# Cross-attention kernel, setup reordered: context turned ahead of Wk, Wv and Wo loaded from ScalarE's queue

**Profile.** One profiled execution on the slowest core, in us unless ns is written; L12 is line 12 of the kernel. 1 busy time (PEld: TensorE's weight loads), 2 busy tenths in 40 slices (PEclk: granted clock), 3 DMA queues, 4 the chain that ended last, 5 costly groups with the idle time before them and its releaser, 6 DMA issues.

```text
span 461.1 us, 7524 instructions
## 1 busy us (share of the span) xinstructions
PE 438.9 (95%) x3038; PEld 399.9 (87%) x3038; DVE 341.0 (74%) x625; ACT 248.9 (54%) x424; POOL 136.0 (30%) x67
## 2 busy tenths in 40 slices
PE   3999999999999999999999999999999998998587
PEld 2988899999999999889999998899998887978387
DVE  2358776877686777767898779988988997769740
ACT  3265655665565555655675666456755655351721
POOL 1507200503050005032603053536033153366320
PEclk9999999999999999999999999999999999999599
DMA  7161110110001002100110021001000005480000
GB/s 211 60 158 10 58 31 11 13 68 17 13 18 62 19 11 32 50 17 13 19 62 19 11 32 49 17 15 12 2 19 11 13 0 109 120 246 1 1 0 21
DMA packets 15111, 19.05 MB, mean 41 GB/s; under 512 B 3955, under 2 KB 10883, under 8 KB 15077
## 3 DMA queue, kind: packets, MB, share of 16 engines
q1 hardware_dynamic: 14788, 17.53, 15.5%
q10 hardware_dynamic: 288, 1.05, 0.7%
HBM read 18.32 MB, written 0.26 MB: 40 GB/s over the span
## 4 chain that ended last, share of the span: by engine, by line
PE 81%; DVE 9%; ACT 7%; DMA 2%; POOL 1%; issue 1%; ACTq 0%
PE turned L615 15%; PE scores L603 8%; PE acc L637 8%; PE acc L635 8%; PE acc L636 8%; PE scores L605 7%; PE scores L604 7%; PE misc L547 3%; PE misc L652 3%; PE scores L926 3%; DVE small L1218 2%; PE misc L541 2%; PE misc L677 2%; DVE pT_l L1228 2%; DMA wk_sb<-in_L_xattn_Wk_dram 2%; ACT prob L989 2%
## 5 line engine op out<-in xcount | busy, mean ns | idle before, releaser
L982 ACT CAST pT_h<-turned 125x512 fp32r<-125x512 f32 x168 | 94.9, 589 | 122.5 <-PE turned L615 121.8
L1228 DVE TENSOR_TENSOR pT_l<-turned,pT_h 125x512 fp32r<-125x512 f32 x168 | 112.2, 686 | 59.5 <-ACT pT_h L982 58.8
L1218 DVE TENSOR_REDUCE small<-scores 128x1 f32<-128x500 f32 x168 | 109.2, 674 | 10.6 <-PE scores L605 10.5
L615 PE MATMUL turned<-ident,prob 128*125 128x128 f32 x672 | 94.7, 276 | 2.9 <-DVE pT_l L1228 2.6
L615 PEld LDWEIGHTS turned<-ident,prob 128*125 128x125 f32 x672 | 87.5, 187 | 10.6 <-DVE pT_l L1228 4.3
L635 PE MATMUL acc<-pT_h,ctx_nh 125*128 125x256 f32 (+1 forms) x288 | 94.6, 329 | 0.0
L989 ACT ACTIVATE prob<-scores,small 128x1500 f32<-128x1500 f32 x56 | 84.9, 1516 | 14.9 <-DVE small L1221 14.9
L637 PE MATMUL acc<-pT_h,ctx_nl 125*128 125x256 f32 (+1 forms) x288 | 86.5, 300 | 0.0
L636 PE MATMUL acc<-pT_l,ctx_nh 125*128 125x256 f32 (+1 forms) x288 | 86.3, 300 | 0.0
L603 PE MATMUL scores<-ctx_th,qk_h 128*128 128x500 f32 x168 | 68.8, 409 | 0.4
L605 PE MATMUL scores<-ctx_th,qk_l 128*128 128x500 f32 x168 | 65.6, 390 | 0.0
(11 more groups left out here) (166 smaller groups left out, 556.4 us busy)
## 6 DMA issues: line engine op xcount, KB each, us to landing
ctx_raw<-in_ctx_dram SPq DMA_DIRECT2D x7, 750.0 KB
rbc<-rden_row SPq DMA_DIRECT2D x15, 128.0 KB, 3.1
rbc<-rden_row SPq DMA_DIRECT2D x8, 192.0 KB, 3.1
eb<-in_L_ffn_expert_b_dram SPq DMA_DIRECT2D x4, 256.0 KB, 5.8
ctx_raw<-in_ctx_dram SPq DMA_DIRECT2D x3, 250.0 KB
wq_sb<-in_L_xattn_Wq_dram ACTq DMA_DIRECT2D x1, 512.0 KB, 5.1
wk_sb<-in_L_xattn_Wk_dram ACTq DMA_DIRECT2D x1, 512.0 KB, 8.6
wv_sb<-in_L_xattn_Wv_dram SPq DMA_DIRECT2D x1, 512.0 KB, 9.3
```

The lines of the kernel that those rows point to most:

```text
L615: last = tr(turned[0:CK, m, 128 * c:128 * c + 128], prob[u][:, CK * j:CK * j + CK], ident[:, :])
L982: nc.scalar.copy(pT_h[0:CK, PLACES[g // NT % 2][t], CPB * k:CPB * k + CPB, :], turned[0:CK, (KB * u + k) % 2, :].rearrange("p (c r) -> p c ...
L1218: m = v.tensor_reduce(bankmax[:, u, k:k + 1], scores[:, k, 0:KW], AX.X, ALU.max)
L1228: v.tensor_tensor(pT_l[0:CK, place, dst, :], turned[0:CK, (KB * u + k) % 2, :].rearrange("p (c r) -> p c r", c=CPB), pT_h[0:CK, place, dst ...
```

**Starting point.**

| | us |
|---|---|
| median of 3 runs | 462.74 |
| lowest, highest | 457.74, 463.01 |
| the profiled execution, its own time | 463.01 |
| its span in the trace | 461.1 |
| TensorE busy (PE) | 438.9 (95%) |
| VectorE busy (DVE) | 341.0 (74%) |
| ScalarE busy (ACT) | 248.9 (54%) |
| GpSimd busy (POOL) | 136.0 (30%) |
| first matmul of the scores in the chain of waits | 23.95 |

**Reference program.**

```python
q = (layernorm(x) @ Wq).reshape(B, N, 16, 64)
k = (context @ Wk).reshape(B, M, 16, 64)
v = (context @ Wv).reshape(B, M, 16, 64)
attn = softmax(einsum('bihd,bjhd->bhij', q, k) / 8)
x = x + einsum('bhij,bjhd->bihd', attn, v).reshape(B, N, 1024) @ Wo
# then x = x + soft_moe(layernorm(x)): 64 experts of 32 slots, softmax over slots and over experts
```

**Change tried.** Five things change, all in the setup. Wv and Wo are loaded from ScalarE's queue, behind Wq and Wk, instead of from SyncE's, behind the context. On TensorE, the turns of context third 0, of xn and of context third 1 stand ahead of the wait for Wk and its turns, and context third 2 is turned ahead of the head products. ScalarE takes the square root of the layernorm first, ahead of its copies. The copies of the first half of wqT and of wkT change engine: wqT's first half and wkT's first half are now VectorE's, wkT's second half ScalarE's. Head product 1 goes to the bank ACC instead of S0. The counts waited for on `setup_act` and `setup_dve` follow from this.

```diff
--- before.py
+++ after.py
@@ -340,8 +340,6 @@
             for k in range(KB):
                 chunks = slice(CPB * k, CPB * k + CPB)
                 sp.dma_start(ctx_raw[:, chunks, :], ctx_v[0][:, chunks, :]).then_inc(ctx0_in[k], 16)
-            sp.dma_start(wv_sb[:, :], Wv).then_inc(wvo_in, 16)
-            sp.dma_start(wo_sb[:, :, :], Wo.rearrange("(j p) n -> p j n", p=128)).then_inc(wvo_in, 16)
 
             def load_ctx(b):
                 sp.wait_ge(ctxT_pe, KB * b)
@@ -568,24 +566,24 @@
             pe.wait_ge(wq_in, 16)
             turn_weight(wq_sb, 0, S0)
             turn_weight(wq_sb, 1, S1)
-            pe.wait_ge(wk_in, 16)
-            turn_weight(wk_sb, 0, S2)
-            turn_weight(wk_sb, 1, T0)
             turn_ctx(0, 0, 1, first=True)
             pe.wait_ge(xn_ready, 1)
             for q in range(NQ):
                 last = tr(bank(ACC)[:, PT * q:PT * q + PT], xn[:, q, :], ident[0:PT, 0:PT])
             last.then_inc(setup_pe, 1)
             turn_ctx(0, 1, 0, first=True)
-            pe.wait_ge(setup_act, 3)
-            head_products(wqT, wkT, 0, T1)
-            head_products(wqT, wkT, 1, S0)
+            pe.wait_ge(wk_in, 16)
+            turn_weight(wk_sb, 0, S2)
+            turn_weight(wk_sb, 1, T0)
             pe.wait_ge(ctxT_lo, 1)
             turn_ctx(0, 2, 1, first=True)
-            pe.wait_ge(setup_dve, 1)
+            pe.wait_ge(setup_dve, 3)
+            head_products(wqT, wkT, 0, T1)
+            head_products(wqT, wkT, 1, ACC)
+            pe.wait_ge(setup_act, 2)
             head_products(wqT, wkT, 2, T0)
-            pe.wait_ge(setup_act, 4)
-            pe.wait_ge(setup_dve, 3)
+            pe.wait_ge(setup_act, 3)
+            pe.wait_ge(setup_dve, 4)
             pe.wait_ge(ctxT_lo, 2)
             make_qk(0, 0, 0)
             pe.wait_ge(ctxT_lo, 3)
@@ -789,33 +787,33 @@
                             head_products(wqT, wkT, 3, T1)
                             pe.wait_ge(wvo_in, 32)
                             turn_weight(wv_sb, 0, ACC)
-                            pe.wait_ge(setup_act, 5)
-                            pe.wait_ge(setup_dve, 4)
+                            pe.wait_ge(setup_act, 4)
+                            pe.wait_ge(setup_dve, 5)
                             pe.wait_ge(qk_lo, 1)
                             make_qk(0, 2, 0)
                         if t == 1:
-                            pe.wait_ge(setup_act, 6)
+                            pe.wait_ge(setup_act, 5)
                             turn_weight(wv_sb, 1, ACC)
                             pe.wait_ge(qk_lo, 2)
                             make_qk(0, 3, 1)
                         if t == 2:
-                            pe.wait_ge(setup_dve, 5)
+                            pe.wait_ge(setup_dve, 6)
                             head_products(wvT, wo_sb, 0, ACC)
                             pe.wait_ge(qk_lo, 3)
                             head_products(wvT, wo_sb, 2, M0)
                             pe.wait_ge(qk_lo, 4)
                             turn_ctx(1, 0, 1)
                         if t == 3:
-                            pe.wait_ge(setup_act, 7)
+                            pe.wait_ge(setup_act, 6)
                             head_products(wvT, wo_sb, 1, ACC)
-                            pe.wait_ge(setup_dve, 6)
+                            pe.wait_ge(setup_dve, 7)
                             turn_ctx(1, 1, 0)
                             pe.wait_ge(ctxT_lo, KB + 1)
                             head_products(wvT, wo_sb, 3, M1)
                         if t == 4:
-                            pe.wait_ge(setup_dve, 7)
+                            pe.wait_ge(setup_dve, 8)
                             turn_ctx(1, 2, 1)
-                            pe.wait_ge(setup_act, 8)
+                            pe.wait_ge(setup_act, 7)
                     part = share(b, t)
                     if part:
                         context_product(part[0], part[1], part[2][0:-1])
@@ -952,6 +950,10 @@
         def _(act):
             act.dma_start(wq_sb[:, :], Wq).then_inc(wq_in, 16)
             act.dma_start(wk_sb[:, :], Wk).then_inc(wk_in, 16)
+            act.dma_start(wv_sb[:, :], Wv).then_inc(wvo_in, 16)
+            act.dma_start(wo_sb[:, :, :], Wo.rearrange("(j p) n -> p j n", p=128)).then_inc(wvo_in, 16)
+            act.wait_ge(ln_var, 1)
+            nc.scalar.activation(lnvar[:, :], lnvar[:, :], ACT.Sqrt).then_inc(ln_std, 1)
 
             def copy_out(n, dst, k, scale=None):
 
@@ -1104,15 +1106,12 @@
                     else:
                         end_step(b, t)
 
-            copy_out(1, wqT[:, 0:4, :], S0)
             copy_out(2, wqT[:, 4:8, :], S1)
-            act.wait_ge(ln_var, 1)
-            nc.scalar.activation(lnvar[:, :], lnvar[:, :], ACT.Sqrt).then_inc(ln_std, 1)
-            copy_out(3, wkT[:, 0:4, :], S2)
             hi_ctx(0, 0, 0, 1)
             hi_ctx(0, 0, 1, 0)
+            copy_out(5, wkT[:, 4:8, :], T0)
+            hi_ctx(0, 0, 2, 1)
             copy_out(6, wqk[:, 0:8:2, :], T1, SCALE)
-            hi_ctx(0, 0, 2, 1)
             hi_qk(0, 0, 0)
             hi_qk(0, 1, 1)
             copy_out(8, wqk[:, 8:16:2, :], T0, SCALE)
@@ -1406,13 +1405,14 @@
                         if t == 4:
                             lo_ctx(1, 1, 2, 1)
 
-            copy_out(4, wkT[:, 4:8, :], T0)
+            copy_out(1, wqT[:, 0:4, :], S0)
             lo_ctx(0, 0, 0, 1)
-            dve.wait_ge(setup_pe, 5)
+            dve.wait_ge(setup_pe, 3)
             v.tensor_copy(xnT[:, :], bank(ACC)[:, 0:TOK]).then_inc(setup_dve, 1)
             lo_ctx(0, 0, 1, 0)
-            copy_out(7, wqk[:, 1:8:2, :], S0, SCALE)
+            copy_out(4, wkT[:, 0:4, :], S2)
             lo_ctx(0, 0, 2, 1)
+            copy_out(7, wqk[:, 1:8:2, :], ACC, SCALE)
             lo_qk(0, 0, 0)
             lo_qk(0, 1, 1)
             for b in range(B):
```

**Effect.** Change in run time: +0.89%.

The changed kernel took 463.15 us (median of 20 runs, 460.93 to 466.20), the kernel before 458.53 us in the same comparison (median of 20, 456.29 to 463.19). The ratio is 1.0089, 95% interval 1.0062 to 1.0114: the change costs 4.1 us (0.0089 x 458.53), between 2.8 and 5.2.

The account below looks back on a forecast made before the run. The prediction took TensorE, 95% busy, to bound the kernel; a setup ending about 1.7 us later, added to 462.74 us, gave 464.4 us, range 458.5 to 467.5.

Parts of the forecast that it names:

- The hole is not filled but grows.: TensorE's 1.96 us wait for Wk in the setup: the first context third lands after Wk, so TensorE waits for context.
- The thirds land at 11.2, 13.2 and 15.2 us.: Context landings in the setup: the last third at 15.18 us as before, the other two estimated at 13.2 and 11.2.
- the sum: TensorE's setup steps added up from the context landings: they end at 25.8 us against 23.95, about 1.7 us later.
- side case: Wv and Wo share the DMA engines with the context: last third at 17.8 us, second 2 us before; 467.3 us.
- the worst case of 472.5 us: Context lands last behind Wv and Wo; TensorE reaches short matmul times later, adding 5 us; over 2% slower: chance 0.04.
- TensorE bounds the setup.: TensorE, 95% busy, bounds the kernel; setup delays or gains before the first scores (23.95 us) pass on nearly whole.

**Why the prediction was right, and where its steps failed.**

**The main cause.** The loads of Wv and Wo were moved to the queue behind Wk, where they pass beside the first batch's context instead of behind it, and the context, for which the setup waits, lands later: its last third at 16.8 us instead of 14.7 to 15.2. With only these two loads moved, the kernel before took 463.49 us, 1.0090 times its time (1.0054 to 1.0126), as much as the whole change with 1.0089 (1.0062 to 1.0114). With only the new order on TensorE it took 460.31 us, 1.0035 (0.9998 to 1.0072).

**Direction and time.** The prediction said slower by less than 2%, 464.4 us; measured were 463.15. That the number came so near is luck, as two errors cancel in it. It added 1.7 us to 462.74 us; the kernel before, measured with more runs, takes 458.53, so the base was 4.2 us too high, and the change adds 4.1, so the loss was 2.4 us too small.

**"The hole is not filled but grows."** Right. TensorE waited 1.96 us for Wk before; in the changed kernel it waited 3.67 us for the first third of the context and 0.82 for the second, with Wk landed at 9.5 us and turned from 14.87 on.

**"The thirds land at 11.2, 13.2 and 15.2 us."** In the changed kernel with the loads of Wv and Wo left where they had been they landed at 10.4, 12.6 and 14.8 us, so even the estimate for an unchanged queue was 0.4 to 0.8 us late. With the loads moved they landed at 11.3, 14.0 and 16.8. For the first third the two errors cancelled; that the later thirds would come 1.4 to 2.0 us later was left out of the sum. It stood in the prediction only as a side case, with the last landing at 17.8 us and 467.3 us in all. This is the step that failed: the queue was treated as a risk, and it was the main term. (That side case is also added up 0.1 us high, and the worst case of 472.5 us 0.2; nothing hangs on it.)

**"TensorE bounds the setup."** In the two profiled executions nearly so: the matmuls were long, and the sum came out at 1.7 us predicted against 1.64 measured between the first scores, at 23.95 and 25.59 us. But that is two errors that cancel too. The turn of the last third started at 16.79 us, 0.8 later than in the sum, and the three rounds of head products behind it, put at 5.1 us, took 4.05 in their new place one behind the other. And it is not true once the matmuls are short. With TensorE kept busy by idle transposes from 1.6 us on, the kernel before reached its first scores at 18.72 us and waited for landings (1.08 us for the second third). In that state a later landing passes on nearly whole: with idle transposes there too, the moved loads alone brought the last third 2.2 us later (16.84 instead of 14.66) and put the first scores at 20.79 us (2.1 later, 2.5 in the median), the whole change at 21.92 (3.2 later, 3.5 in the median). The last 1.1 us are, by the traces, the new order: two rounds of head products that were done while the last third was on its way now stand behind it. From the turn of that third to the scores it took 3.96 us in the old order and 5.40 in the new. The medians of these two, 460.08 and 461.08 us, agree, but their intervals overlap.

**The clock.** With the loads moved alone and no idle transposes, TensorE waited 1.05 and 0.50 us for thirds; after that the granted clock was 0.50 (1.2 GHz) from 16.8 to 23.5 us, and the two rounds of qk took 3.75 us where 2.04 are enough at 2.4 GHz. From the turn of the last third to the first scores it took 6.75 us, against 3.96 with idle transposes: 2.8 us of clock in that execution. With idle transposes ahead of and in the waits the same kernel's loss was 2.3 us (1.0050, 1.0025 to 1.0076) instead of 4.1 (1.0054 to 1.0126); these intervals overlap, so the row shows the fall and the times only agree with its price. Nor do the waits alone explain the fall: in the changed kernel with idle transposes ahead of its first two thirds, waits of 1.42 and 1.27 us at the same places were followed by none. The prediction had a clock effect only in its worst case, and of 5 us. The Trainium skill, "TensorE: Matmul & The Clock Gate", section "HAM oscillation — how this bites in real kernels", describes a kernel whose waits for DMA let the clock fall so that the work behind them starts slow; the row with the fall agrees in that order of events.

**What stays open.** The two parts do not add up: the new order alone cost about 1.6 us and the moved loads alone 4.1, but the whole change 4.1. The ratios would add up to 1.0125 against 1.0089; with 0.36% either way on each part and 0.26% on the whole, that difference isn't told from none, and the clock's part varies between executions. This wasn't settled. Nor was it shown what, besides the waits, brings the clock down, nor on a trace that the kernel before is usually at short matmul times early; it is inferred from the times.

**What to carry to other kernels.**

Moving a load to another queue is not free when the transfers share the DMA engines: bytes that stood behind the critical transfer now pass beside it. Before work is reordered to fill a wait, look up whether its inputs land before the wait ends; here the first came 0.6 us too late at best (at 10.4 us with the loads left where they were, Wk at 9.8), and each engine's fixed order turned that into a wait for work that was ready. And compare more than one execution: the profiled one may hide, as it seems to here, that another resource bounds the stage in the usual case.

**What the runs showed of the hardware.**

- The column of the granted clock read 1.00 in the first 25 us of the profiled kernel before, while four turns took 0.83 us and more and two rounds of qk 3.68. With the loads moved alone and a granted clock of 0.50 shown, the same rounds took 3.68 us too (3.75 in the timeline, against 2.04 with short times). So early in this trace the column did not show the lower level, and the durations are the better witness. TensorE was busy without a gap from 9.83 us on (6.00 of the 6.00 us from 18 to 24), and yet its matmuls stayed long until 25.8 us; with idle transposes from 1.6 us on four turns took 0.66 us by 9.5 us.
- TensorE fell to a granted clock of 0.50 after waits of only 1.05 and 0.50 us within 3 us, with only Wv and Wo moved. In the changed kernel with idle transposes ahead of its first two thirds, waits of 1.42 and 1.27 us within 3 us were followed by no fall.
- Mostly context, 125 partitions wide, kept the DMA engines 0.33 to 0.34 busy at 119 to 125 GB/s (12 to 15 us), while they moved 289 to 294 GB/s when the weights of 128 partitions passed too (4 to 6 us).
